# Query lengths of the rotary attention: squares taken from chip memory, the second pair's lengths placed in front of the first scores

**Trace summary.** One profiled execution on the slowest core, in us unless ns is written; L12 is line 12 of the kernel. 1 busy time (PEld: TensorE's weight loads), 2 busy tenths in 40 slices (PEclk: granted clock), 3 DMA queues, 4 the chain that ended last, 5 costly groups with the idle time before them and its releaser, 6 DMA issues.

```text
span 662.5 us, 21240 instructions
## 1 busy us (share of the span) xinstructions
PE 585.1 (88%) x9214; PEld 419.9 (63%) x9214; DVE 334.3 (50%) x726; ACT 395.8 (60%) x900; POOL 185.3 (28%) x244
## 2 busy tenths in 40 slices
PE   6999979979988987986699999996988999899996
PEld 5666547737745764763487777665766767665553
DVE  4677544326425524633457745668655487554200
ACT  2789666586567568658837847742543534443664
POOL 9002232112212212224622100247643365420000
PEclk9999999899989989999959999987887988878899
DMA  8999261001000000000000001000000000000000
GB/s 327 422 424 421 78 258 33 2 0 32 3 0 30 0 0 1 3 1 1 1 2 4 2 3 35 2 2 3 3 3 2 3 3 4 3 2 1 1 18 18
DMA packets 7191, 35.67 MB, mean 54 GB/s; under 512 B 3138, under 2 KB 3522, under 8 KB 4802
## 3 DMA queue, kind: packets, MB, share of 16 engines
q1 hardware_dynamic: 7106, 34.42, 13.2%
HBM read 33.86 MB, written 0.56 MB: 52 GB/s over the span
## 4 chain that ended last, share of the span: by engine, by line
PE 63%; ACT 15%; DVE 11%; issue 4%; DMA 3%; POOL 2%; SPq 1%; ACTq 0%; DVEq 0%; POOLq 0%
PE banks L466 8%; PE banks L452 5%; PE banks L546 5%; PE banks L795 4%; PE banks L378 4%; PE banks L345 3%; PE banks L598 3%; DMA arena<-in_img 3%; PE banks L308 3%; PE banks L1084 3%; PE banks L432 2%; PE banks L1002 2%; PE banks L573 2%; PE banks L1071 2%; PE banks L562 2%
## 5 line engine op out<-in xcount | busy, mean ns | idle before, releaser
L426 POOL TENSOR_TENSOR ES<-ES,stats 98x272 f32<-98x272 f32 x48 | 33.2, 692 | 137.2 <-DVE stats L422 137.1
L1171 ACT ACTIVATE arena<-arena 128x3072 f32<-128x3072 f32 x16 | 44.2, 2765 | 19.7 <-DMA arena<-in_img 19.5
L460 ACT COPY arena<-banks 128x272 f32<-128x272 f32 x96 | 32.9, 388 | 36.6 <-PE banks L452 36.2
L1667 POOL TENSOR_TENSOR arena<-arena,NR 128x544 f32<-128x544 f32 x32 | 40.2, 1258 | 51.8 <-DVE NR L1446 51.7
L452 PEld LDWEIGHTS banks<-PH,VT 32*64 32x64 f32 x1536 | 41.7, 135 | 14.6 <-issue 12.2
L546 PE MATMUL banks<-Z,arena 64*128 64x272 f32 x256 | 47.6, 486 | 2.3 <-DVE NR L1446 1.8
L452 PE MATMUL banks<-PH,VT 32*64 32x68 f32 x1536 | 48.5, 228 | 0.9 <-ACT arena L460 0.9
L795 PE MATMUL banks<-arena,VT 128*64 128x256 f32 x384 | 46.6, 393 | 2.0 <-DMA arena<-in_img 1.9
L308 PE MATMUL banks<-SQ,consts 128*128 128x272 f32 (+1 forms) x112 | 37.5, 438 | 11.8 <-ACT SQ L317 8.5
L339 POOL TENSOR_SCALAR Z<-NR,lvec 128x272 f32<-128x272 f32 x32 | 21.2, 666 | 93.9 <-DVE NR L333 74.0
L345 PE MATMUL banks<-Z,AB 128*128 128x272 f32 x128 | 37.0, 410 | 5.6 <-POOL Z L339 4.5
(11 more groups left out here) (208 smaller groups left out, 1283.2 us busy)
## 6 DMA issues: line engine op xcount, KB each, us to landing
arena<-in_img SPq DMA_DIRECT2D x16, 1536.0 KB, 15.3
arena<-in_ff_r SPq DMA_DIRECT2D x1, 2064.0 KB, 11.1
LW<-in_layers SPq DMA_DIRECT2D x4, 483.5 KB, 3.5
arena<-in_rot_w SPq DMA_DIRECT2D x1, 1216.0 KB, 6.3
PH<-in_w_patch SPq DMA_DIRECT2D x1, 768.0 KB, 3.9
arena<-in_win_w SPq DMA_DIRECT2D x1, 704.0 KB, 4.0
out<-arena SPq DMA_DIRECT2D x8, 68.0 KB
arena<-in_top_w SPq DMA_DIRECT2D x1, 512.0 KB, 3.4
```

The lines of the kernel that those rows point to most:

```text
L426: nc.gpsimd.tensor_tensor(probs(p, half), probs(p, half), per_row(rc, p, half), ALU.mult).then_inc(probs_ready[p], 1)
L460: nc.scalar.copy(QO[:, p, j:IMG:4, :, :].rearrange("p s h t -> p s (h t)"), bank(p, j % 2)[:, 0:N].rearrange("p (s c) -> p s c", s=SETS)). ...
L1171: nc.scalar.activation(sqi[tick % SQ_RING], img[tick % RING], ACT.Square).then_inc(img_sq, 1)
L1667: nc.gpsimd.tensor_tensor(q, q, NR[:, p].rearrange("p k (i t) -> p k i t", t=T), ALU.add).then_inc(r_done[p], 1)
```

**Timings so far.**

| | before |
|---|---|
| median of three runs | 663.68 us (662.41 to 666.32) |
| the profiled execution | 664.58 us, span 662.5 us |
| mean granted clock of TensorE | 0.936 of full speed |
| busy in the span: TensorE, ScalarE, VectorE, GpSimd | 88%, 60%, 50%, 28% |
| 440 to 460 us: TensorE, VectorE busy; clock | 13.99, 16.75 of 20 us; 0.80 |
| 460 to 480 us: TensorE, VectorE busy; clock | 19.21, 13.41 of 20 us; 0.77 |
| 480 to 500 us: TensorE, VectorE busy; clock | 18.16, 11.77 of 20 us; 0.91 |

**Computes.**

```python
q = _rmsnorm(_rope(q), q_norm_w)          # _rmsnorm: x * rsqrt(mean(x * x, -1) + EPS) * w
k = _rmsnorm(_rope(k), k_norm_w)
scores = einsum('bqgtd,bqgsd->bqgts', q, k) * scale
scores = where(mask, scores, NEG)
attn = softmax(scores, axis=-1)
out = einsum('bqgts,bqgsd->bqgtd', attn, v)
...
return out @ wo.T
```

**Patch.** ScalarE squares the finished query (after rotation and addition) from the chip memory tile `QQ` rather than the projection from the banks, one even step later; the fourth pair of each eight heads is squared in step 8. VectorE no longer waits for the square before the cosines. The lengths of the first two pairs are summed in step 5, where it was step 3, and those of the second two in step 8, ahead of the first scores, where it was step 7. ScalarE makes 1/length in step 8, after VectorE has read the first scores, and the second scores wait until the sums have been read.

```diff
--- before.py
+++ after.py
@@ -600,13 +600,15 @@
             last.then_inc(y_psum[p], 1)
 
         def act_rot_squares(act, p, k):
-            act.wait_ge(centered[p], C_TILE + 2 * k + 2)
-            nc.scalar.activation(squares(p)[:, :, :, k % 2, :], both(p), ACT.Square).then_inc(squared[p], 2)
+            act.wait_ge(r_done[p], k + 2)
+            if k % QUADS >= 2:
+                act.wait_ge(var_psum[p], K_TILE + 1 + 8 * (k // QUADS) + 4)
+            nc.scalar.activation(squares(p)[:, :, :, k % 2, :], QQ[:, :, p, :, k % QUADS, :], ACT.Square).then_inc(
+                squared[p], 2)
 
         def act_rot_lengths(act, p, g):
             done = 2 * (K_TILE + 1) + 16 * g
-            act.wait_ge(var_psum[p], K_TILE + 1 + 8 * g + 8)
-            act.wait_ge(r_turned[p], 2 + 2 * QUADS * (g + 1))
+            act.wait_ge(s_biased[p], 2 * (A_ROT + g - A_WIN) + 1)
             for two in range(2):
                 at = slice(64 * two, 64 * two + HH)
                 nc.scalar.activation(qr[at, p].rearrange("p k c -> p (k c)"), bank(p, 0)[at, N:N + 64], ACT.Ln,
@@ -668,10 +670,11 @@
             if n == R_S0:
                 pe.wait_ge(r_done[p], 1 + QUADS * g + QUADS)
                 pe.wait_ge(keys_ready[p], LAYERS + 1)
-                pe.wait_ge(rstd_ready[p], 2 * (K_TILE + 1) + 16 * g + 8)
+                pe.wait_ge(squared[p], K_TILE + 1 + 8 * g + 8)
+                pe_rot_lengths(pe, p, 1)
                 pe_rot_scores(pe, p, 0)
             elif n == R_S1:
-                pe.wait_ge(s_biased[p], 2 * (a - A_WIN) + 1)
+                pe.wait_ge(rstd_ready[p], 2 * (K_TILE + 1) + 16 * g + 8)
                 pe_rot_scores(pe, p, 1)
             elif n in TURN_OF:
                 pe_rot_turn(pe, p, a, TURN_OF[n])
@@ -682,7 +685,10 @@
 
         def act_rot_pass(act, p, g, n):
             a = A_ROT + g
-            if n in (R_S1, R_SM):
+            if n == R_S0:
+                act_rot_squares(act, p, QUADS * g + QUADS - 1)
+                act_rot_lengths(act, p, g)
+            elif n in (R_S1, R_SM):
                 act_rot_exp(act, p, a, n - R_S1)
             elif n in TURN_OF:
                 act_rot_turned(act, p, a, TURN_OF[n])
@@ -1033,10 +1039,10 @@
                             pe.wait_ge(v_ready[p], LAYERS + 2)
                         pe_rot_query(pe, p, rotw[:, k, :])
                     else:
-                        pe.wait_ge(squared[p], K_TILE + 2 * k + 3)
                         pe.wait_ge(r_turned[p], 2 * k + 3)
-                        if n % 4 == 3:
-                            pe_rot_lengths(pe, p, n // 4)
+                        if n == 5:
+                            pe.wait_ge(squared[p], K_TILE + 1 + 8 * g + 4)
+                            pe_rot_lengths(pe, p, 0)
                         pe_rot_query(pe, p, rotw[:, ROT_PAIRS + k, :])
                 elif kind == "top":
                     if n == 0:
@@ -1275,10 +1281,8 @@
                     else:
                         act_values(act, p, LAYERS + 1)
                 elif kind.startswith("heads"):
-                    if n % 2 == 0:
-                        act_rot_squares(act, p, QUADS * g + n // 2)
-                    elif n == 2 * QUADS - 1:
-                        act_rot_lengths(act, p, g)
+                    if n % 2 == 0 and n:
+                        act_rot_squares(act, p, QUADS * g + n // 2 - 1)
                 elif kind == "top":
                     if n == 3 and p < PIECES - 1:
                         copy_mask(p)
@@ -1441,7 +1445,6 @@
                         dve.wait_ge(r_done[p], 1 + k)
                     dst, table = NR[:, p].rearrange("p k (i t) -> p k i t", t=T), sin_t
                 else:
-                    dve.wait_ge(squared[p], K_TILE + 2 * k + 3)
                     dst, table = QQ[:, :, p, :, k % QUADS, :], cos_t
                 nc.vector.tensor_tensor(dst, both(p), table.unsqueeze(1).unsqueeze(1).to_broadcast([128, HALVES, IMG, T]),
                                         ALU.mult).then_inc(r_turned[p], 1)
```

**Forecast.** In the rotary stage TensorE hardly idles, and what it idles for is VectorE, whose chain doesn't contain the square. 663.7 + 4.4 + 2.3 - 2.7 = 667.7 us; predicted 667.5 us, range 661 to 672 us.

**After the run.** Run time went up by 4.3%.

The changed kernel takes 690.62 us (689.67 to 692.32, four executions), against 663.04 us for the kernel before beside it: a ratio of 1.0427, with a 95% interval of 1.0394 to 1.0461. It is slower by 27.6 us; the forecast was 667.5 us, with a range that ended at 672. Where executions of a kernel lie over 1.5% above its shortest, its ratio is taken of the others alone.

The account below looks back on a forecast made before the run.

Parts of the forecast that it names:

- The lengths that now need sum and square: Second pair's lengths before the first scores: waiting for sum and 0.64 us square costs some 0.4 us per piece, 2.3 us.
- The gap of VectorE that the moved lengths open: First pair's lengths leave TensorE's gap during VectorE's chain before the next cosines: 4 x 1.1 = 4.4 us lost.
- the removed waits: Places where the square really ended VectorE's, then TensorE's wait: 2.1 us once, about 0.6 us at start; 2.7 us gained.
- The rival of the prediction: VectorE starts earlier at all six L553 waits, saving some 5 of 12.2 us; moved lengths find gaps: 659 us; faster 0.15.

**Why the prediction was wrong.**

**The main cause.** The kernel went from 663.0 to 690.6 us because the second pair's lengths (64 small matmuls that sum the squares of the third and fourth pair of heads) now stand in front of the first scores and need a square that is made late. Two things come of it. TensorE stands still in eight places, 12.9 us in all, for a square that ScalarE makes after the rotation and the sum, and in six of the eight only after copying another piece's results out of the banks. And TensorE does lengths, scores and the next piece's lengths, three groups of 64 small matmuls, in a row, in three of six rows at half clock from end to end (2.1 us a group, where it takes 1.2 us at full clock). Moving only the second pair's lengths, with all squares taken early, gave 664.6 us. With the fourth square made late on top, 681.6 us: 17.0 us for the late square alone; of the 17.9 us between the two profiles 10.2 are idle and 7.7 are slower matmuls. The rest of the change on top of that gave 690.6 us, 9.0 us more, and by the profiles only 1.4 us of it is idle and 8.3 us are slower matmuls.

**The shares depend on the order.** The changed kernel with its fourth square taken early, so that nothing waits for that square, still took 671.2 to 689.8 us, as the mean clock fell from 0.929 to 0.898; its two shortest executions alone lie 1.6% over the kernel before. So the late square is not needed for a loss, nor the row of three groups. The late square alone costs 17.0 us, the two moves without it 6.8 to 25.5 us (18.7 at the median), and both together 27.6 us. They don't add up; that both slow the same matmuls is the likely reason, and isn't shown. What is shown is that the two moves of lengths are free one by one (664.6 and 664.0 us) and dear together. That it is the row of groups which makes them so was tried only by parting it with added matmuls (676.8 us, within the range without them), and stays the likeliest reading.

**The lengths that now need sum and square, forecast at some 0.4 us for three pieces in each pass, 2.3 us.** That TensorE would wait was right, but for what and how long was not. The profile after shows 12.9 us in eight waits, 1.6 us each and up to 2.75. The forecast let the square start when the sum is done. In six of the eight waits the sum isn't what holds it: ScalarE first copies what TensorE has just made for another piece (five times the transposes, once a mix with the values), and TensorE then waits 1.37 us for the end of that copy and a square of 0.68 us, however much it did before. At 504.44 us the square started 2.5 us after its sum was done. Six waits of 1.37 us are 8.2 us. In the other two, of 1.97 and 2.75 us, the sum does end last: in the longer one it stood behind another piece's product on GpSimd until 458.77 us, and the transposes of the turn, which should have covered it, took 0.89 us at full clock. Matmuls put behind the transposes do cover the copy and the square: they brought five of the eight waits down to 0.24 or 0.25 us.

**The gap of VectorE that the moved lengths open, forecast at 4.4 us.** With the first pair's lengths in step 5 and three squares from finished queries, but the second pair's lengths where they were, the kernel took 664.0 us, the same as the kernel before beside it (664.3 us). Idle time did grow, by 2.6 us, where this term and the removed waits together (4.4 less 2.7) came to 1.7 us. But it was given back by 3.7 us of faster matmuls. The forecast priced each group at a fixed 1.23 us, and idle time as lost.

**The removed waits, forecast to give back 2.7 us.** The size came, but as far as the runs show by luck: the waits for the cosines went from 12.2 to 9.5 us. They fell further, to 8.0 us, where every square was still waited for and only the second pair's lengths were moved. They rose to 13.7 us where those lengths stayed, three of the four squares of a pass were taken from finished queries and the first pair's lengths were in step 5. What the missing squares gave by themselves no run shows.

**The step that failed most: the clock was left out of the sum.** The 17.1 us by which TensorE's busy time grew have no term in the forecast, though the kernel before had clocks of 0.80, 0.77 and 0.91 in the three stretches of 20 us from 440 to 500 us. In stretches of 2 us, before the change, the clock fell to half in a stand of 5.88 us (453 to 459 us) and stayed there until about 465 us. After it, TensorE stood for 2.35 and for 2.75 us between 453 and 461 us; the clock fell at the end of the second stand and was at half from 462 to 474 us with TensorE busy all the while, after 1.00 from 456 to 460 us. The Trainium skill (TensorE: Matmul & The Clock Gate, section "A second HAM failure mode: psum-queue depth-cycling") tells of a kernel in which TensorE stands still briefly between groups of matmuls and the clock goes to and fro between its two levels; the trace agrees, with 1.00 from 456 to 460 us, 0.50 from 462 to 474 us and 1.00 from 496 to 498 us. An experiment shows that it can be bought off: eight matmuls of 272 columns, whose results nobody uses, put into each wait brought the changed kernel from 690.6 to 679.4 us, and the mean clock from 0.906 to 0.937.

**The rival of the prediction**, that the missing squares let all six waits shrink and the kernel come to 659 us, did not come about: no kernel of this change did better than the one before beyond its interval.

**What to carry to other kernels.**

When work is moved behind a longer chain of engines, look at what stands in front of it in each engine's list, and not only at when its inputs are ready. If the operation in front waits for TensorE itself, nothing that TensorE does before that point covers the wait: here it was 1.37 us in six of eight places. A kernel in which the late square stands ahead of those copies in ScalarE's list was not tried. Where TensorE is busy 90% in a stage and its clock already dips, price each new stand twice: once for the stand (10.2 us here) and once for the matmuls that follow it at half clock (7.7 us). Small groups of matmuls that are free one move at a time may not be so when two moves lay them in a row; try the moves together before trusting the parts.

**What the runs showed of the hardware that was not expected.**

In stretches of 2 us (busy time and number of instructions of TensorE, its weight loads, VectorE, ScalarE and GpSimd, then the granted clock, the DMA share and GB/s) the clock stayed at half, 1.2 GHz of 2.4, through 12 us without a gap. Kernel after:

```profile
462.00:464.00 2.00, 2.00 (x74) 2.00 (x73) 0.00 (x0) 0.00 (x0) 0.00 (x0) 0.50 0.00 0
464.00:466.00 2.00, 2.00 (x74) 2.00 (x72) 0.92 (x2) 0.00 (x0) 0.00 (x0) 0.50 0.03 8
466.00:468.00 2.00, 2.00 (x35) 1.76 (x34) 1.25 (x2) 1.75 (x5) 0.51 (x1) 0.50 0.01 4
468.00:470.00 2.00, 2.00 (x32) 1.30 (x30) 1.45 (x2) 0.05 (x1) 1.71 (x2) 0.50 0.01 4
470.00:472.00 2.00, 2.00 (x64) 1.87 (x60) 0.00 (x0) 1.36 (x3) 0.17 (x1) 0.50 0.03 8
472.00:474.00 2.00, 2.00 (x28) 1.71 (x26) 1.26 (x2) 0.39 (x1) 0.00 (x0) 0.50 0.00 0
```

Before the change, after a stand twice as long (5.88 us against 2.75) and with one group of lengths and then the projections (L546), it was back sooner:

```profile
460.00:462.00 2.00, 2.00 (x47) 1.87 (x46) 1.29 (x3) 0.00 (x0) 1.61 (x2) 0.50 0.04 8
462.00:464.00 2.00, 2.00 (x12) 1.19 (x8) 0.72 (x1) 0.60 (x2) 1.20 (x2) 0.50 0.00 0
464.00:466.00 2.00, 2.00 (x26) 1.54 (x26) 0.65 (x2) 1.34 (x5) 0.60 (x1) 0.59 0.00 0
466.00:468.00 2.00, 2.00 (x68) 1.55 (x61) 1.63 (x4) 0.45 (x1) 1.22 (x1) 1.00 0.00 0
```

So a TensorE that never idles in a stretch is no proof of a full clock. And one program, the changed kernel with its fourth square taken early, took 671.2 to 689.8 us in four executions, its mean clock falling from 0.929 to 0.898 as the time rose, where the changed kernel's four stayed within 2.7 us.

Added matmuls made the changed kernel faster by 11.2 us. An order in which the lengths of step 5 stand behind the projection, with no added work, was not tried, as TensorE would then write a PSUM bank that VectorE is reading. The Trainium skill (PSUM — Partial Sum Buffer, section "PSUM bank collisions raise a hardware error") says that this raises an error; no run here shows it.
